# Graph attention on 8192 nodes: attention four steps behind the comparison in place of five, the shared column spread after the search of words

## The chip, the cores and the metric

The kernel runs on one core of one Trainium2 chip. The metric is the time of one execution on the device in microseconds (us); lower is better.

## The reference

x is 8192 x 128, adj is 8192 x 8192 with a 1 at about one place in 2048 (four edges in a row on average), and there are four heads of 32 features.

```
h = relu(layernorm(x))
wh = h @ weight                       # 8192 x 4 heads x 32
logit_parent, logit_child = wh . a_src, wh . a_dst      # 8192 x 4
e = leaky_relu(logit_parent[i] + logit_child[j], 0.2)
att = softmax(where(adj[i, j] > 0, e, -9e15), over j)
out = x + sum over j of att[i, j] * wh[j]
```

## The kernel before

A first stage makes a table in device memory, 8193 rows of 132 floats: the 128 features of wh and the four child logits of each node, and a mean row. Then the adjacency is read once, 256 MB in 64 tiles of 128 rows. Its rows have so few edges that the kernel finds the places of the ones, gathers the table's rows for them, and does the softmax on what it gathered.

A tile goes through the engines in steps of a loop. The constants at the top say how many steps behind the comparison each part runs. For the tile whose comparison is in step 0:

- Step 0: SyncE has loaded its 128 x 8192 floats as four chunks of 1 MB into `adj_ring`, which holds eight chunks (`load_tile`, L399). ScalarE turns chunks 0 and 2 into 0 and 1 with a Sign (L544) and a Relu (L550), VectorE chunks 1 and 3 with a comparison (`convert`, L749). A chunk's place is loaded again when it was read.
- Step 1: TensorE packs the 8192 columns into 1024 words per row, eight bits and the position as one exact float (`begin_words` L1200, `pack` L1211).
- Step 2: VectorE searches the words: `find_words` (four maxima, L784), `find_codes` (L789), the largest 16 codes (L795 to L803), and from these the indices of the edges (`make_index`, L843). A row has five places of its own (OWN). Rows with more edges send the surplus to other partitions, one each; TensorE and ScalarE move the record (`sum_begin` L1220, `keep_begin` L604, `record_edges` L1226, `keep_record` L608). When the index is ready, GpSimd starts the gathers: first one for the surplus edges of the tile before (`fetch_edge`, L502), then five for the tile's own places (L496), one column of 128 rows each.
- Step 3: `take_surplus` (L817) puts the surplus edge of each partition into the index of that step. So the edge gather of a tile is issued when the index of the next tile is made, in step 3.
- Step ATTENDED, 5 before the change: VectorE does the softmax. `spread_child_out` (L861) takes the child logits of the edge gather, `make_to_row` (L867) makes the matrix that sends them back, TensorE returns them to their row (`return_child`, L1233), and then come `add_logits` (L875), `add_more_logits` (L881), `leak_logits` (L887), `mask_logits` (L892), `find_max` (L897), `shift_logits` (L902), an exponential on ScalarE (L617), `sum_exps` (L907), `invert_sums`, `make_shares` (L916), `pick_shares` (L921, after `send_shares` on TensorE, L1239), and `multiply` (L933 and L937).
- Step SUMMED, 6 before: TensorE adds the six products and x (`add_up`, L1245, L1248, L1249); ScalarE keeps the sum (`keep_out`, L621). SyncE sends finished tiles out in parcels.

The order within a step is written by hand, as calls in `step` of each engine (L942 on VectorE, L1252 on TensorE, L624 on ScalarE), and semaphores tie the engines together. Within a step VectorE does one instruction of the softmax of one tile and one of the search of another in turn, so that each fills the wait for the result of the one before. The wait at the head of `spread_child_out` is this:

```
def spread_child_out(t, k, before):
    dve.wait_ge(edge_gathered[k], 16 * before + 16)
```

## Time and profile before

| | |
|---|---|
| Median of 3 runs | 778.25 us (777.6 to 778.36) |
| The profiled execution | 777.24 us, of which the span of the trace is 775.4 us |
| VectorE (DVE) busy | 670.4 us, 86% |
| TensorE (PE) matmuls busy | 563.2 us, 73% |
| ScalarE (ACT) busy | 561.6 us, 72% |
| GpSimd (POOL) busy | 453.2 us, 58% |
| DMA | 299.09 MB, mean 386 GB/s |
| Mean granted clock of TensorE | 0.823 |

Times are microseconds from the start of the span, and durations of single instructions also microseconds where the timeline is shown. Engines are PE (TensorE), DVE (VectorE), ACT (ScalarE), POOL (GpSimd) and SP (SyncE), whose own queue is SPq. "Issue to landing" is the time from the start of the instruction that issues a DMA to the semaphore that tells of its end. An instruction of VectorE starts while the one before it drains, so starts lie closer together than the durations.

### The profile page before, as it was taken

How to read it: one execution, taken by the hardware profiler on the slowest of the kernel's cores; microseconds unless marked ns; L12 is line 12 of the kernel's file. 1: busy time of each engine (PE TensorE's matmuls, PEld its weight loads, DVE VectorE, ACT ScalarE, POOL GpSimd, SP SyncE). 2: the span in 40 equal slices, each digit the busy share in tenths (PEclk: the TensorE clock that was granted, in tenths of full speed). 3: DMA queues.
4: the chain of work that ended last, by engine and by line, in shares of the span. 5: the costliest groups of instructions: out<-in, count | busy, mean ns of one | idle time of the engine just before them, and what ended most of it. 6: DMA issues, size and time to landing. Idle time of an engine off the chain costs nothing.

```text
span 775.4 us, 12750 instructions
## 1 busy us (share of the span) xinstructions
PE 563.2 (73%) x2710; PEld 367.9 (47%) x2757; DVE 670.4 (86%) x2670; ACT 561.6 (72%) x679; POOL 453.2 (58%) x397
## 2 busy tenths in 40 slices
PE   0586578777787778777777777877778777877775
PEld 0572235444454444455445444545445444445544
DVE  8835899989989988998999998999899898899875
ACT  1799987777777876777776876778777787677610
POOL 3002576666665766667666576667665776666661
PEclk9989788878887887887887887887888788788876
DMA  8987999999999999999999999999999999999820
GB/s 327 412 305 292 417 411 411 413 416 415 414 413 415 416 416 413 414 415 416 415 414 414 419 412 416 415 414 416 415 414 414 415 415 416 414 415 415 331 56 20
DMA packets 53315, 299.09 MB, mean 386 GB/s; under 512 B 11071, under 2 KB 12735, under 8 KB 20530
## 3 DMA queue, kind: packets, MB, share of 16 engines
q1 hardware_dynamic: 41010, 281.36, 88.6%
q0 software_dynamic: 12288, 17.55, 6.4%
q8 instruction: 5, 0.08, 0.0%
q14 instruction: 12, 0.10, 0.0%
HBM read 298.78 MB, written 8.52 MB: 396 GB/s over the span
## 4 chain that ended last, share of the span: by engine, by line
PE 33%; DMA 31%; DVE 13%; ACT 11%; issue 9%; POOL 1%; DVEq 1%; ACTq 0%; SPq 0%; POOLq 0%
DMA adj_ring<-in_adj_dram 31%; PE words L1211 13%; PE summed L1248 8%; ACT edge L544 5%; PE words L1200 4%; DVE edge L749 3%; ACT edge L550 3%; DVE work L933 3%; PE small L1233 2%; PE summed L1245 2%; PE summed L1249 2%; DVE work L867 1%; DVE share_more L921 1%; PE words L1173 1%; DVE work L937 1%
## 5 line engine op out<-in xcount | busy, mean ns | idle before, releaser
L496 POOL DMA_INDIRECT near_all<-table,index x320 | 369.8, 1156 | 161.2 <-issue 161.2
L1211 PE MATMUL words<-edge,eye_bits 128*128 128x512 bf16 x978 | 265.5, 410 | 10.4 <-ACT edge L550 5.7
L544 ACT ACTIVATE edge<-adj_ring 128x2048 bf16<-128x2048 f32 x128 | 243.7, 1905 | 6.6 <-DMA adj_ring<-in_adj_dram 5.4
L550 ACT ACTIVATE edge<-edge 128x2048 bf16<-128x2048 bf16 x128 | 244.4, 1910 | 4.0
L1211 PEld LDWEIGHTS words<-edge,eye_bits 128*128 128x128 bf16 x1024 | 102.7, 114 | 147.7 <-issue 64.9
L749 DVE TENSOR_SCALAR edge<-adj_ring 128x2048 bf16<-128x2048 f32 x128 | 158.0, 1235 | 8.6 <-DMA adj_ring<-in_adj_dram 8.6
L502 POOL DMA_INDIRECT near_all<-table,index x64 | 76.5, 1196 | 143.9 <-issue 109.2
L1233 PE MATMUL small<-child_more,work 128*128 128x44 f32 x128 | 29.9, 327 | 152.1 <-DVE work L867 152.1
L1248 PE MATMUL summed<-work,eye 128*128 128x128 f32 x640 | 127.9, 373 | 1.2 <-DVE work L937 1.2
L1248 PEld LDWEIGHTS summed<-work,eye 128*128 128x128 f32 x640 | 118.3, 279 | 1.4 <-DVE work L937 1.4
L1233 PEld LDWEIGHTS small<-child_more,work 128*128 128x128 f32 x128 | 23.3, 228 | 156.5 <-DVE child_more L861 156.5
L604 ACT ACTIVATE found<-small 128x1 f32<-128x1 f32 x64 | 10.9, 171 | 118.1 <-PE small L1220 118.1
L784 DVE MAX8 found<-words 128x8 int32<-128x256 f32 x256 | 91.1, 418 | 4.9 <-PE words L1211 3.5
L1200 PE MATMUL words<-pos_row,pos_weight 64*128 64x512 bf16 x128 | 59.8, 565 | 0.7 <-ACT parent L563 0.7
L933 DVE TENSOR_TENSOR work<-near_all,share 128x640 f32<-128x640 f32 x64 | 52.3, 817 | 0.0
L617 ACT ACTIVATE expd<-logit 128x64 f32<-128x64 f32 x64 | 16.4, 256 | 46.6 <-DVE logit L902 46.6
L921 DVE SCALAR_TENSOR_TENSOR share_more<-slot_of,edge_record,small 128x44 f32<-128x44 f32 x64 | 16.6, 260 | 30.9 <-PE small L1239 30.9
L849 DVE TENSOR_SCALAR work<-place,found 128x128 f32<-128x128 f32 x64 | 22.1, 345 | 19.8 <-ACT found L604 18.2
L1249 PE MATMUL summed<-work 128*128 128x128 f32 x128 | 38.8, 405 | 0.0
L1245 PE MATMUL summed<-x_all,eye 128*128 (+1 forms) x128 | 37.0, 378 | 0.0
L1249 PEld LDWEIGHTS summed<-work 128*128 128x128 f32 x128 | 34.0, 325 | 0.0
L1220 PEld LDWEIGHTS small<-found,before 128*128 128x128 f32 x128 | 24.3, 194 | 18.9 <-DVE used L807 10.4
(103 smaller groups left out, 765.8 us busy)
## 6 DMA issues: line engine op xcount, KB each, us to landing
adj_ring<-in_adj_dram SPq DMA_DIRECT2D x256, 1024.0 KB, 18.7
near_all<-table,index POOLq DMA_INDIRECT x384, 5.6
table<-near_all SPq DMA_DIRECT2D x4, 1056.0 KB, 5.2
x_all<-in_x_dram SPq DMA_DIRECT2D x4, 1024.0 KB, 10.2
out_dram<-x_all SPq DMA_DIRECT2D x3, 1024.0 KB, 17.9
out_dram<-x_all SPq DMA_DIRECT2D x1, 512.0 KB, 23.3
out_dram<-x_all SPq DMA_DIRECT2D x1, 256.0 KB, 2.0
out_dram<-x_all SPq DMA_DIRECT2D x4, 64.0 KB, 1.6
```

The costliest lines, as they stand in the source:

```text
L496: pool.indirect_dma_start(near[k][:, s, :], None, table, bass.IndirectOffsetOnAxis(ap=index[k][:, s:s + 1].bitcast(U32), axis=0), bounds_c ...
L502: pool.indirect_dma_start(near[of][:, OWN, :], None, table, bass.IndirectOffsetOnAxis(ap=index[k][:, SLOTS:DECODED].bitcast(U32), axis=0), ...
L544: nc.scalar.activation(edge[b][:, q * CHUNK:(q + 1) * CHUNK], adj_ring[:, b * CHUNKS + q, :], ACT.Sign) \
L550: nc.scalar.activation(edge[b][:, q * CHUNK:(q + 1) * CHUNK], edge[b][:, q * CHUNK:(q + 1) * CHUNK], ACT.Relu).then_inc(edges_by_scalar, 1)
L749: nc.vector.tensor_scalar(edge[b][:, q * CHUNK:(q + 1) * CHUNK], adj_ring[:, s, :], 0.0, None, ALU.is_gt).then_inc(edges_by_vector, 1)
L784: done = nc.vector.max(words_found[b][:, 8 * f:8 * f + 8], words[b][:, f * QUARTER:(f + 1) * QUARTER])
L933: nc.vector.tensor_tensor(product[b][:, 0:OWN, :].rearrange("p s (h f) -> p s h f", h=H), near[k][:, 0:OWN, 0:D].rearrange("p s (h f) -> p ...
L1200: nc.tensor.matmul(words[b][:, h * BANK:(h + 1) * BANK], pos_weight[:], pos_row[:, h * BANK:(h + 1) * BANK], start=True, stop=False)
L1211: done = nc.tensor.matmul(words[b][:, h * BANK:(h + 1) * BANK], eye_bits[:, c, :], edge[b][:, at:at + BANK], start=False, stop=(c == BITS ...
L1233: nc.tensor.matmul(child_back, to_row[k % 2], child_more[:].rearrange("p s h -> p (s h)"), start=True, stop=True).then_inc(child_returned, 1)
L1248: nc.tensor.matmul(summed[b][:, 0:D], eye[:], product[b][:, s, :], start=False, stop=False)
L1249: nc.tensor.matmul(summed[b][:, 0:D], to_row[b], product[b][:, OWN, :], start=False, stop=True) \
```

## The change

Attention of a tile runs four steps behind its comparison (ATTENDED 4), and its sum and what is kept of it follow one step later as before (SUMMED and KEPT 5). In VectorE's step `spread_child_out` moves from the head of the step to behind `find_words`; each later instruction of the softmax up to `shift_logits` moves one place down among those of the search. In TensorE's step `add_up` of the tile before comes ahead of `return_child`.

```diff
--- before.py
+++ after.py
@@ -46,9 +46,9 @@
     PACKED = 1
     LISTED = 2
     TAKING = 3
-    ATTENDED = 5
-    SUMMED = 6
-    KEPT = 6
+    ATTENDED = 4
+    SUMMED = 5
+    KEPT = 5
     PIECES = 4
     SET = TILES // PIECES
     GROUP = 4
@@ -950,37 +950,38 @@
                 converting = is_tile(t) and not (isinstance(t, int) and t < 2)
                 finding, taking, attending = is_tile(listed), is_tile(taken_of), is_tile(attended)
                 if attending:
-                    spread_child_out(attended, ak, before)
                     make_to_row(attended, ak)
                 if taking:
                     take_surplus(taken_of, tk, fb)
                 if finding:
                     find_words(listed, fb)
                 if attending:
-                    add_logits(attended, ak, before)
+                    spread_child_out(attended, ak, before)
                 if finding:
                     find_codes(listed, fb)
                 if attending:
-                    add_more_logits(attended)
+                    add_logits(attended, ak, before)
                 if finding:
                     find_first8(listed, fb)
                 if attending:
-                    leak_logits(attended)
+                    add_more_logits(attended)
                 if finding:
                     remove_first8(listed, fb)
                 if attending:
-                    mask_logits(attended, ak)
+                    leak_logits(attended)
                 if finding:
                     find_next8(listed, fb)
                 if attending:
-                    find_max(attended)
+                    mask_logits(attended, ak)
                 if finding:
                     count_surplus(listed, fb)
                     mark_lone(listed, fb)
                 if attending:
-                    shift_logits(attended)
+                    find_max(attended)
                 if finding:
                     place_lone(listed, fb)
+                if attending:
+                    shift_logits(attended)
                 if finding or taking:
                     split_codes(listed, fb, fk)
                 if attending:
@@ -1254,10 +1255,10 @@
                 listed, fk, _ = at(i, r, LISTED)
                 attended, ak, _ = at(i, r, ATTENDED)
                 added, dk, _ = at(i, r, SUMMED)
+                if is_tile(added):
+                    add_up(added, dk % 2)
                 if is_tile(attended):
                     return_child(attended, ak)
-                if is_tile(added):
-                    add_up(added, dk % 2)
                 if is_tile(packed):
                     begin_words(packed, nk % 2)
                     pack(packed, nk % 2, (0, 1))
```

On VectorE, inside the loop, this stood around the border of two steps before (L937 is the last instruction of a step; L861 is `spread_child_out`, L867 `make_to_row`, L817 `take_surplus`, L784 `find_words`, L789 `find_codes`):

```order
L937 TENSOR_TENSOR work<-near_all,share_edge 128x128 [waits edge_share_made]
L861 SCALAR_TENSOR_TENSOR child_more<-slot_of,edge_record,near_all 128x44 [waits edge_gathered1]
L867 TENSOR_SCALAR work<-place_one,edge_record 128x128 [waits tile_summed]
L817 SCALAR_TENSOR_TENSOR chosen,found<-slot_of,edge_record 128x11 [waits edge_recorded]
L336 REGISTER_ALU [waits ends_kept]
L784 MAX found<-words 128x8 [waits words_packed]
L784 MAX found<-words 128x8 x3
L875 ISA [waits gathered1]
L875 TENSOR_TENSOR logit<-near_all,parent 128x20
L789 TENSOR_TENSOR codes<-found,bit_mask 128x256 [waits words_read]
```

and this stands there now:

```order
L937 TENSOR_TENSOR work<-near_all,share_edge 128x128 [waits edge_share_made]
L867 TENSOR_SCALAR work<-place_one,edge_record 128x128 [waits tile_summed]
L817 SCALAR_TENSOR_TENSOR chosen,found<-slot_of,edge_record 128x11 [waits edge_recorded]
L784 MAX found<-words 128x8 [waits ends_kept,words_packed]
L784 MAX found<-words 128x8 x3
L861 SCALAR_TENSOR_TENSOR child_more<-slot_of,edge_record,near_all 128x44 [waits edge_gathered1]
L789 TENSOR_TENSOR codes<-found,bit_mask 128x256 [waits words_read]
L875 ISA [waits gathered1]
L875 TENSOR_TENSOR logit<-near_all,parent 128x20
L795 MAX found<-codes 128x8 [waits codes_made]
```

The spreading (L861) has gone from the second row to the sixth, behind the four maxima, and its wait for `edge_gathered` with it.

Later in the same step, before, from the mark of lone rows (L811) to the index (L843):

```order
L811 TENSOR_SCALAR lone<-found 128x1
L902 TENSOR_TENSOR logit<-logit,row_max 128x64 [waits row_max_made]
L822 TENSOR_TENSOR found<-found,lone 128x1 [waits lone_made]
L829 CAST code_int<-found 128x17 [waits taken_made,top_final]
L830 TENSOR_SCALAR code_exp<-found 128x17
L833 TENSOR_SCALAR far<-found 128x16
L907 TENSOR_REDUCE exp_sum<-expd 128x4 [waits exp_made]
L838 SCALAR_TENSOR_TENSOR code_or<-code_int,code_exp 128x17 [waits code_split]
L912 RECIPROCAL exp_inv<-exp_sum 128x4 [waits exp_summed]
L843 TENSOR_SCALAR index<-code_or 128x17 [waits code_joined]
```

and now:

```order
L811 TENSOR_SCALAR lone<-found 128x1
L897 TENSOR_REDUCE row_max<-logit 128x4 [waits logit_masked]
L822 TENSOR_TENSOR found<-found,lone 128x1 [waits lone_made]
L902 TENSOR_TENSOR logit<-logit,row_max 128x64 [waits row_max_made]
L829 CAST code_int<-found 128x17 [waits taken_made,top_final]
L830 TENSOR_SCALAR code_exp<-found 128x17
L833 TENSOR_SCALAR far<-found 128x16
L907 TENSOR_REDUCE exp_sum<-expd 128x4 [waits exp_made]
L838 SCALAR_TENSOR_TENSOR code_or<-code_int,code_exp 128x17 [waits code_split]
L912 RECIPROCAL exp_inv<-exp_sum 128x4 [waits exp_summed]
L843 TENSOR_SCALAR index<-code_or 128x17 [waits code_joined]
```

`shift_logits` (L902) has changed places with `place_lone` (L822), and `find_max` (L897) now stands between L811 and L822. The index (L843) still comes behind `sum_exps` (L907), which waits for the exponential.

On TensorE, at the border of two steps, before (L1226 `record_edges`, L1233 `return_child`, L1245 to L1249 `add_up`, L1200 `begin_words`):

```order
L1226 MATMUL small<-found,work 128x14 [waits begin_kept,to_edge_made]
L1233 MATMUL small<-child_more,work 128x44 [waits to_row_made,child_spread_out]
L1245 MATMUL summed<-x_all,eye 128x128
L1248 MATMUL summed<-work,eye 128x128 [waits product_made]
L1248 MATMUL summed<-work,eye 128x128 x4
L1249 MATMUL summed<-work 128x128
L1200 MATMUL words<-pos_row,pos_weight 128x512 [waits words_read]
L1200 MATMUL words<-pos_row,pos_weight 128x512
```

and now, with every line number one higher:

```order
L1227 MATMUL small<-found,work 128x14 [waits begin_kept,to_edge_made]
L1246 MATMUL summed<-x_all,eye 128x128 [waits out_staged]
L1249 MATMUL summed<-work,eye 128x128 [waits product_made]
L1249 MATMUL summed<-work,eye 128x128 x4
L1250 MATMUL summed<-work 128x128
L1234 MATMUL small<-child_more,work 128x44 [waits to_row_made,child_spread_out]
L1201 MATMUL words<-pos_row,pos_weight 128x512 [waits words_read]
L1201 MATMUL words<-pos_row,pos_weight 128x512
```

`return_child` (now L1234) has gone behind the six products of `add_up`.

## Rows read from the trace of the kernel before

**Rows 1.** Page, part 2: what the DMA engines moved in 40 equal slices of the span

```profile
GB/s 327 412 305 292 417 411 411 413 416 415 414 413 415 416 416 413 414 415 416 415 414 414 419 412 416 415 414 416 415 414 414 415 415 416 414 415 415 331 56 20
```

**Rows 2.** Loads of the adjacency (L399), 90 to 720 us, issue to landing

```profile
DMA to landing us min/median/max: 11.6/18.9/20.9
```

**Rows 3.** Waits, 100 to 715 us: total us, times, longest us

```profile
PE small L1233 <- DVE work L867: 140.0, 57, 3.4
...
DVE edge L749 <- DMA adj_ring<-in_adj_dram: 8.4, 23, 1.1
```

**Rows 4.** Timeline, one step of the loop: start, us, engine, line, operation, tiles, count

```profile
716.92 0.17 DVE L843 TENSOR_SCALAR index<-code_or 128x17 int32<-128x17 int32 x1
...
718.12 1.21 POOL L502 DMA_INDIRECT near_all<-table,index  x1 [2.59 <-issue]
...
722.23 0.26 DVE L861 SCALAR_TENSOR_TENSOR child_more<-slot_of,edge_record,near_all 128x44 f32<-128x44 f32 x1
...
722.75 1.42 DVE L784 MAX8 found<-words 128x8 int32<-128x256 f32 x4
...
724.09 0.16 DVE L875 TENSOR_TENSOR logit<-near_all,parent 128x20 f32<-128x20 f32 x1
724.21 0.42 DVE L789 TENSOR_TENSOR codes<-found,bit_mask 128x256 int32<-128x256 int32 x1
...
726.65 0.22 DVE L902 TENSOR_TENSOR logit<-logit,row_max 128x64 f32<-128x64 f32 x1
726.78 0.16 DVE L822 TENSOR_TENSOR found<-found,lone 128x1 f32<-128x1 f32 x1
...
727.21 0.26 DVE L907 TENSOR_REDUCE exp_sum<-expd 128x4 f32<-128x64 f32 x1
...
727.59 0.17 DVE L843 TENSOR_SCALAR index<-code_or 128x17 int32<-128x17 int32 x1
```

**Rows 5.** Edge gathers (L502): of 300 to 400, at 84.5, 92 to 104, at 758 us

```profile
DMA to landing us min/median/max: 5.5/5.6/5.7
DMA to landing us min/median/max: 6.1/6.1/6.1
DMA to landing us min/median/max: 6.0/6.3/6.6
DMA to landing us min/median/max: 2.4/2.4/2.4
```

**Rows 6.** Timeline: an index early in the loop, and one followed by a late gather

```profile
186.57 0.17 DVE L843 TENSOR_SCALAR index<-code_or 128x17 int32<-128x17 int32 x1
...
272.27 0.17 DVE L843 TENSOR_SCALAR index<-code_or 128x17 int32<-128x17 int32 x1
275.62 1.55 POOL L502 DMA_INDIRECT near_all<-table,index  x1 [3.85 <-issue]
```

**Rows 7.** Timeline, the fourth step: index of tile 1, edge gather of tile 0, next search

```profile
83.49 0.18 DVE L843 TENSOR_SCALAR index<-code_or 128x17 int32<-128x17 int32 x1
...
84.54 1.13 POOL L502 DMA_INDIRECT near_all<-table,index  x1 [5.72 <-DVE index L843]
...
88.93 0.42 DVE L789 TENSOR_TENSOR codes<-found,bit_mask 128x256 int32<-128x256 int32 x1
```

**Rows 8.** Timeline, TensorE at the start of a step with the clock low

```profile
722.83 0.63 PE L1233 MATMUL small<-child_more,work 128*128 128x44 f32 x2 [2.52 <-DVE work L867]
...
723.82 2.34 PE L1248 MATMUL summed<-work,eye 128*128 128x128 f32 x10
...
725.95 0.63 PE L1249 MATMUL summed<-work 128*128 128x128 f32 x2
```

**Rows 9.** Timeline of the end: index of tile 63, its edge gather and spreading

```profile
748.62 0.17 DVE L843 TENSOR_SCALAR index<-code_or 128x17 int32<-128x17 int32 x1
...
758.04 1.00 POOL L502 DMA_INDIRECT near_all<-table,index  x1 [0.30 <-issue]
...
763.01 0.26 DVE L861 SCALAR_TENSOR_TENSOR child_more<-slot_of,edge_record,near_all 128x44 f32<-128x44 f32 x1
```

## The prediction, made before the changed kernel had run

> **What bounds the kernel now.** I read four views. The page's slices first: from the fifth to the 37th the DMA engines move 411 to 419 GB/s, the same whatever the engines do [rows 1]. Then the loads of the adjacency: between 90 and 720 us no chunk landed earlier than 11.6 us after its issue, and half of them later than 18.9 us [rows 2]. A chunk of 1 MB at 415 GB/s takes 2.5 us, so several chunks are always in line: the transfers never run dry, and their pace, one tile in (727.59 - 186.57)/50 = 10.82 us [rows 4, 6], is the pace of the loop. Third, the waits: VectorE waited only 8.4 us for chunks in all, 23 times [rows 3]. So it is hardly faster than the transfers. What it loses, the ring of eight chunks (21.6 us deep) hides at first, and what it can't win back later is paid at the end, when the last chunks have landed and the last tiles still have to be worked off.
>
> Fourth, the timeline of a step, for the edge gather, whose landing the softmax waits for. The index starts at 716.92 and GpSimd's edge gather at 718.12, 1.20 us later [rows 4]. It lands 5.5 to 5.7 us after that start while chunks stream [rows 5]; I take 5.65. So it has landed 6.85 us after the index. Before the change the spreading (L861) that needs it comes a whole step later, and no row of waits names it.
>
> **The change part by part.**
>
> *The wait at the spreading.* Now the spreading of a tile stands in the step behind the one that issues its gather. In the shown step the search of words starts at 722.75 and the codes at 724.21; with the spreading gone from 722.23 and L875 from 724.09, the new place is reached at about 723.9, 7.0 us after the index [rows 4]. That is as late as the landing. But this step, like nearly every one, had TensorE in it: TensorE waited 2.5 us a step for the head of VectorE's step (140.0 us in 57) [rows 3], and the change starts it earlier, so VectorE comes to the new place sooner, I estimate at 6.0 to 6.6 us, and stands there until 6.85. The gather becomes a link of a loop: index, gather, spreading, search, next index. Its length: 1.20 + 5.65 to the landing; 0.20 from the spreading to the codes (L861 to L867 in the old order took 0.17, and a little for the wait); from the codes to the index 727.59 - 724.21 = 3.38 [rows 4]; and 0.25 for the new order. Sum 10.68 us.
>
> *The 0.25.* The exponential's result is read (L907) 0.56 us after `shift_logits` starts (726.65 to 727.21), and just then VectorE gets there anyway [rows 4]. Now the shift stands behind L822 and behind the maximum, which starts later too; I put the shift 0.25 us later against the codes, and L907 and the index with it. From nothing (the gaps swallow it) to 0.3 is possible.
>
> *TensorE.* `add_up` first means that its start waits for the multiplication alone, no more for L861 and L867. From that start to the end of `add_up` it needs 2.8 us with the clock low (723.82 to 726.58) [rows 8]; the spreading ends about as late, so `return_child` follows at once. Then TensorE's chain to `send_shares` is shorter than VectorE's road to it, except with the clock low, when 0.3 us is left over. I estimate that for one step of six, so 0.05 us a step: the loop is 10.73 us.
>
> *Late gathers.* Three of the edge gathers started 3.35 us after the index, as at 275.62 after 272.27 [rows 6], and landed 0.35 us slower too. Before, nobody waited. Now each costs 2.15 + 0.35 = 2.5 us, together 7.5 us.
>
> *The first steps.* Before, they ran faster than the transfers, to work off the tiles that had landed: ten steps from 83.49 to 186.57, 103.1 us [rows 6, 7]. The gather of tile 0 starts at 84.54 and lands at 90.6, but the codes were started at 88.93 [rows 7], so there already is a wait of 1.9 us. Ten steps of 10.73, with 1.7 us for the slower landings of the first three gathers (6.1, 6.0 and 6.6) [rows 5] and 0.4 off for their quicker starts, are 108.6 us: **+5.5**.
>
> *The next 50 steps.* 50 x 10.73 + 7.5 = 544.0 against 541.0 us [rows 4, 6]: **+3.0**. The ring covers this for the transfers: a delay of 8.5 us is less than the 11.6 us of the shortest line [rows 2], so the last chunk lands when it did, and the gathers stay slow until then. The last one or two gathers before 727.59 + 8.5 then find empty queues (2.4 us in place of 5.65, [rows 5]) but VectorE needs 6 us by itself: **-0.8**.
>
> *The end.* Two steps without chunks to wait for, in which TensorE starts some 0.4 us earlier: **-0.7**. Then what the change saves: one step of softmax alone. But not a whole one. The edge gather of tile 63 stands on GpSimd behind the one of tile 62 and five others: it starts 758.04 - 748.62 = 9.42 us after the index and lands 2.4 us later, at 760.44. The spreading stood at 763.01 [rows 9] and now follows the landing: -2.57, and -0.2 because TensorE has nothing else then: **-2.8**. The fetches of GpSimd, not VectorE, are late next.
>
> The sum: 5.5 + 3.0 - 0.8 - 0.7 - 2.8 = **+4.2 us**, and 777.24 + 4.2 = 781.4 for the profiled execution. The median is 1.0 us above that execution, so 782.4 us. ScalarE costs nothing: its 561.6 us of work are 8.8 us a tile, inside 10.7; were VectorE faster than that, ScalarE would be next. SyncE issues the parcels behind the chunks, before and now, and GpSimd's six gathers a tile keep their order.
>
> **A rule against the landing.** The rows show 5.65 us from issue to landing with chunks streaming and 2.4 without [rows 5]. The Trainium skill, "DMA: Bandwidth & Descriptors", section "Anatomy of one DMA — SWDGE (gpsimd) path", fits 2.0 us and the bytes at 436 GB/s; for 128 rows of 528 bytes that is an estimate of 2.2 us. By it nobody would wait for the edge gather in the loop, and the result would be the first rival's. The trace agrees with it only where the queues are empty.
>
> **The rivals.**
>
> 1. *The loop wins back what it loses; faster.* If the loop of the gather is 10.6 us or less (0.25 for the order and 0.05 for TensorE left out give 10.38), VectorE gains 0.2 us or more a step on the transfers and has caught up by the last chunk. Only the end is left: -0.7 - 2.8, so 778.25 - 3.5 = 774.7 us. For it: both small terms are estimates, and 60 steps multiply each; TensorE's wait at the head of the step goes. Against it: 1.20, 5.65 and 3.38 are read from rows, and the late gathers come anyway. Deciding point: 0.1 us a step.
> 2. *Level.* The loop is 10.65: 60 x 0.08 = 4.8 us of the sum go, and the median stays within 0.2% (1.6 us, about what a measurement of this kernel can tell from no change).
> 3. *TensorE joins the loop; slower by more.* With the clock low `return_child` comes 0.3 us late in every step and `add_more_logits` (L881) waits. If it is so in all 50 steps, not in one of six, 50 x 0.3 x 5/6 = 12 us more: 794 us. For it: the clock is low through the start of the shown step [rows 8]. Against it: the granted mean is 0.823, and TensorE idles less at the head.
>
> **How the numbers follow.** My forecast, the gather as a link of the loop that is a little longer than a tile's transfers, has 0.50, with 780 to 788 for itself; level 0.12; rival 1 0.26; rival 3 0.12. Slower by over 0.2% is 0.50 + 0.12 = 0.62, the same 0.12, faster 0.26. The range goes from rival 1's 774.5 to 791, short of rival 3's full price.
>
> **What would show it.** Right: a row of waits at L861 for the gather, 0.3 to 0.8 us in most steps, in all 20 to 50 us; VectorE's waits for chunks nearly gone after the first steps; steps of about 10.7 us with three near 13; the index of tile 63 about 7 us later than 748.62; and the spreading of tile 63 directly behind its landing. Wrong: no wait at L861, or VectorE waiting for chunks in the second half as before; then the end alone counts. If L881 waits in most steps, it is rival 3.

## The result, and the profile after

The changed kernel takes 800.12 us (median of 6 runs, 792.64 to 803.54) against 778.04 us for the one before in the same comparison (6 runs, 777.52 to 779.79): a ratio of 1.027, 95% interval 1.0235 to 1.0305. It is slower, as forecast, but by 22 us where 4.2 were worked out, and outside the range given. Its runs also spread over 11 us, those of before over 2. The profiled execution took 802.36 us, its span 800.5 us, 25.1 us more than the 775.4 of before.

From the page of the changed kernel: what the DMA engines moved in 40 slices, the two lines of the chain that ended last (by engine, by line), the group of the spreading (busy us, mean ns, then idle before it and the releaser), and the loads with their time to landing.

```profile
GB/s 328 400 283 300 418 412 416 411 408 414 413 408 414 415 375 408 413 402 406 411 409 412 408 349 409 408 390 406 405 414 393 329 389 410 394 399 401 295 51 16
...
DMA 31%; DVE 28%; PE 16%; issue 14%; ACT 8%; POOL 1%; POOLq 1%; DVEq 1%; ACTq 1%; SPq 0%
DMA near_all<-table,index 30%; PE words L1212 8%; ACT edge L544 4%; DVE found L784 3%; DVE codes_left L799 3%; DVE found L803 2%; DVE found L795 2%; DVE codes L789 2%; PE words L1201 2%; DVE edge L749 2%; ACT edge L550 2%; DVE exp_sum L907 1%; ACT expd L617 1%; PE small L1234 1%; PE summed L1249 1%
...
L861 DVE SCALAR_TENSOR_TENSOR child_more<-slot_of,edge_record,near_all 128x44 f32<-128x44 f32 x64 | 16.8, 263 | 53.2 <-DMA near_all<-table,index 53.1
...
adj_ring<-in_adj_dram SPq DMA_DIRECT2D x256, 1024.0 KB, 9.2
```

[Rows 1] had 411 to 419 GB/s in every slice of the loop. Now slices fall to 375, 349 and 329: the transfers have too little in line at times, and no longer set the pace. The chain of waits goes through the gathers for 30% of the span, and the spreading (L861) stands 53.1 us for its gather, in a row that did not exist before.

Loads of the adjacency in the changed kernel, 90 to 730 us, the view of [rows 2]:

```profile
DMA to landing us min/median/max: 4.9/9.2/13.9
```

The median is 9.2 us where it was 18.9: at 2.5 us a chunk between three and four in line, and at times two. Waits of the changed kernel, 100 to 740 us (total us, times, longest), the view of [rows 3]:

```profile
PE summed L1249 <- DVE work L937: 80.4, 58, 1.7
...
DVE child_more L861 <- DMA near_all<-table,index: 46.0, 40, 4.0
...
PE small L1234 <- DVE child_more L861: 41.2, 42, 4.6
...
DVE share_more L921 <- PE small L1240: 14.5, 20, 1.3
DVE work L849 <- ACT found L604: 8.0, 18, 0.6
```

VectorE's waits for chunks (L749) are gone. TensorE's wait at `return_child`, 140.0 us in [rows 3], is 41.2, and since `add_up` now comes first it waits there for the last product, 80.4 us. In 22.5 us VectorE waits for TensorE: directly for `send_shares` (L921), and for the `found` that ScalarE copies from TensorE's sum (L849). These two waits are not new. The kernel before has them at the same two places, 38.7 us in all, in rows of the view of [rows 3] that are not among those shown there:

```profile
DVE share_more L921 <- PE small L1239: 26.3, 56, 0.5
...
DVE work L849 <- ACT found L604: 12.4, 9, 1.5
```

What is new is how they fall: before, 0.5 us at L921 in nearly every step and more than 1 us at L849 in eight of the fifty steps counted below; now up to 1.25 us at L921 and 0.6 at L849, nearly always together.

The timeline of the changed kernel: index of tile 1, then of tiles 11 and 61, where [rows 7], [rows 6] and [rows 4] show 83.49, 186.57 and 727.59.

```profile
85.10 0.18 DVE L843 TENSOR_SCALAR index<-code_or 128x17 int32<-128x17 int32 x1
...
195.72 0.17 DVE L843 TENSOR_SCALAR index<-code_or 128x17 int32<-128x17 int32 x1
...
755.25 0.17 DVE L843 TENSOR_SCALAR index<-code_or 128x17 int32<-128x17 int32 x1
```

With them the 25.1 us of the two profiled executions divide:

| stretch | before | after | difference | predicted |
|---|---|---|---|---|
| start to tile 1's index | 83.49 | 85.10 | +1.6 | 0 |
| ten steps | 103.1 | 110.6 | +7.5 | +5.5 |
| fifty steps | 541.0 | 559.5 | +18.5 | +3.0 |
| from there to the end | 47.8 | 45.3 | -2.5 | -4.3 |

The +1.6 is ahead of anything that the change touches; the other kernels below reach that index between 82.9 and 85.3 us.

The fifty steps are of three kinds, sorted by what their spreading waited for (counts and means over the 50, against 10.82 us each):

| kind | steps | mean us | together |
|---|---|---|---|
| gather started 3.35 us after the index | 3 | 14.24 | +10.3 |
| waited for its gather | 29 | 10.80 | -0.7 |
| spreading came later than the landing, TensorE being late | 18 | 11.32 | +9.0 |

One step of each kind. First a late gather:

```profile
282.11 0.17 DVE L843 TENSOR_SCALAR index<-code_or 128x17 int32<-128x17 int32 x1
...
285.46 1.87 POOL L502 DMA_INDIRECT near_all<-table,index  x1 [4.35 <-issue]
...
292.15 0.27 DVE L861 SCALAR_TENSOR_TENSOR child_more<-slot_of,edge_record,near_all 128x44 f32<-128x44 f32 x1 [4.01 <-DMA near_all<-table,index]
...
295.96 0.17 DVE L843 TENSOR_SCALAR index<-code_or 128x17 int32<-128x17 int32 x1
```

The edge gather starts 3.35 us after the index, the spreading waits 4.01 us for it, and the step is 13.85 us long. Then TensorE in the changed kernel, the pack of one step (336 to 343) and of the next (347 to 352):

```profile
336.06 1.03 PE L1201 MATMUL words<-pos_row,pos_weight 64*128 64x512 bf16 x2
337.02 3.60 PE L1212 MATMUL words<-edge,eye_bits 128*128 128x512 bf16 x8
340.41 0.42 PE L1221 MATMUL small<-found,before 128*128 128x1 f32 x2
340.70 1.79 PE L1212 MATMUL words<-edge,eye_bits 128*128 128x512 bf16 x4
342.32 0.32 PE L1240 MATMUL small<-share,work 128*128 128x44 f32 x2
...
347.63 0.60 PE L1201 MATMUL words<-pos_row,pos_weight 64*128 64x512 bf16 x2
348.17 1.90 PE L1212 MATMUL words<-edge,eye_bits 128*128 128x512 bf16 x8
349.90 0.28 PE L1221 MATMUL small<-found,before 128*128 128x1 f32 x2
350.04 1.02 PE L1212 MATMUL words<-edge,eye_bits 128*128 128x512 bf16 x4
351.19 0.42 PE L1240 MATMUL small<-share,work 128*128 128x44 f32 x2
```

and VectorE meanwhile:

```profile
338.96 0.17 DVE L843 TENSOR_SCALAR index<-code_or 128x17 int32<-128x17 int32 x1
...
341.08 0.34 DVE L849 TENSOR_SCALAR work<-place,found 128x128 f32<-128x128 f32 x1 [0.57 <-ACT found L604]
342.68 0.26 DVE L921 SCALAR_TENSOR_TENSOR share_more<-slot_of,edge_record,small 128x44 f32<-128x44 f32 x1 [1.25 <-PE small L1240]
...
346.97 0.25 DVE L861 SCALAR_TENSOR_TENSOR child_more<-slot_of,edge_record,near_all 128x44 f32<-128x44 f32 x1
...
350.79 0.17 DVE L843 TENSOR_SCALAR index<-code_or 128x17 int32<-128x17 int32 x1
```

The eight matmuls took 3.60 us with the clock at its lower level, 1.90 at the upper: the granted clock was 0.50 from 336.06 to 340.40 us and 1.00 from 347.63 to 350.00, which is 1.2 and 2.4 GHz. `send_shares` behind them comes 6.3 us after the first matmul of its step's words in the one and 3.6 in the other. VectorE loses 0.57 and 1.25 us, reaches the spreading 8.0 us after the index, about 1 us later than gathers mostly land, and the step is 11.83 us long. Of the fifty packs of eight 19 ran wholly at the lower level. One of those fell into a step with a late gather; the other 18 are exactly the 18 steps of the table's last row. In the kernel before, none of the same fifty packs took longer than 2.8 us. There the lower level fell on `add_up` and `begin_words`, as in [rows 8]: the granted clock was 0.50 from 722.80 to 727.60 us.

The 29 steps that waited for their gather add up by themselves, in means: 1.18 us from the index to the gather's start, 5.79 from there to the spreading, 3.83 from there to the next index, 10.80 in all. In the three with a late start the parts are 3.39, 7.04 and 3.81.

The end of the changed kernel, to [rows 9]: index instruction one step after tile 63's, edge gather of tile 63, its spreading, its last product.

```profile
781.16 0.18 DVE L843 TENSOR_SCALAR index<-code_or 128x17 int32<-128x17 int32 x1
...
784.51 0.99 POOL L502 DMA_INDIRECT near_all<-table,index  x1 [2.60 <-issue]
...
786.97 0.27 DVE L861 SCALAR_TENSOR_TENSOR child_more<-slot_of,edge_record,near_all 128x44 f32<-128x44 f32 x1 [3.35 <-DMA near_all<-table,index]
...
792.21 0.28 DVE L937 TENSOR_TENSOR work<-near_all,share_edge 128x128 f32<-128x128 f32 x1
```

### The profile page after: what moved, and what is told of

Same layout as the page of the kernel before. It is cut to its first block, busy times and chain, and to the rows that moved or that the text cites. A ratio compares the mean times of both kernels' runs of the same rounds, so it can differ in the third digit from the quotient of the medians.

```text
span 800.5 us, 12726 instructions
## 1 busy us (share of the span) xinstructions
PE 583.2 (73%) x2756; PEld 349.9 (44%) x2757; DVE 665.6 (83%) x2670; ACT 554.8 (69%) x679; POOL 451.4 (56%) x397
## 3 DMA queue, kind: packets, MB, share of 16 engines
q0 software_dynamic: 12288, 17.55, 6.5%
## 4 chain that ended last, share of the span: by engine, by line
DMA 31%; DVE 28%; PE 16%; issue 14%; ACT 8%; POOL 1%; POOLq 1%; DVEq 1%; ACTq 1%; SPq 0%
DMA near_all<-table,index 30%; PE words L1212 8%; ACT edge L544 4%; DVE found L784 3%; DVE codes_left L799 3%; DVE found L803 2%; DVE found L795 2%; DVE codes L789 2%; PE words L1201 2%; DVE edge L749 2%; ACT edge L550 2%; DVE exp_sum L907 1%; ACT expd L617 1%; PE small L1234 1%; PE summed L1249 1%
## 5 line engine op out<-in xcount | busy, mean ns | idle before, releaser
L1212 PE MATMUL words<-edge,eye_bits 128*128 128x512 bf16 x1024 | 292.4, 428 | 3.4 <-ACT edge L550 3.4
L1249 PE MATMUL summed<-work,eye 128*128 128x128 f32 x640 | 113.9, 339 | 85.8 <-DVE work L937 85.8
L502 POOL DMA_INDIRECT near_all<-table,index x64 | 78.0, 1220 | 170.5 <-issue 124.6
L1212 PEld LDWEIGHTS words<-edge,eye_bits 128*128 128x128 bf16 x1024 | 106.5, 118 | 139.8 <-issue 76.2
L749 DVE TENSOR_SCALAR edge<-adj_ring 128x2048 bf16<-128x2048 f32 x128 | 156.6, 1224 | 0.0
L1249 PEld LDWEIGHTS summed<-work,eye 128*128 128x128 f32 x640 | 98.7, 238 | 98.1 <-DVE work L937 98.0
L784 DVE MAX8 found<-words 128x8 int32<-128x256 f32 x256 | 91.1, 419 | 3.8 <-PE words L1212 3.5
L1234 PE MATMUL small<-child_more,work 128*128 128x44 f32 x128 | 32.5, 348 | 48.6 <-DVE child_more L861 48.1
L861 DVE SCALAR_TENSOR_TENSOR child_more<-slot_of,edge_record,near_all 128x44 f32<-128x44 f32 x64 | 16.8, 263 | 53.2 <-DMA near_all<-table,index 53.1
L1234 PEld LDWEIGHTS small<-child_more,work 128*128 128x128 f32 x128 | 24.5, 239 | 61.5 <-DVE child_more L861 61.1
L1201 PE MATMUL words<-pos_row,pos_weight 64*128 64x512 bf16 x128 | 47.2, 456 | 0.7 <-ACT parent L563 0.7
L604 ACT ACTIVATE found<-small 128x1 f32<-128x1 f32 x64 | 10.3, 161 | 46.3 <-PE small L1221 45.8
L1227 PE MATMUL small<-found,work 128*128 128x14 f32 x128 | 23.5, 259 | 24.9 <-DVE work L854 24.9
L1227 PEld LDWEIGHTS small<-found,work 128*128 128x128 f32 x128 | 19.6, 192 | 50.4 <-DVE work L854 50.0
L1240 PEld LDWEIGHTS small<-share,work 128*128 128x128 f32 x128 | 21.8, 196 | 33.6 <-DVE share L916 29.3
L1246 PE MATMUL summed<-x_all,eye 128*128 (+1 forms) x128 | 30.8, 323 | 2.7 <-issue 2.7
```

What stands on the lines that cost most here:

```text
L502: pool.indirect_dma_start(near[of][:, OWN, :], None, table, bass.IndirectOffsetOnAxis(ap=index[k][:, SLOTS:DECODED].bitcast(U32), axis=0), ...
L749: nc.vector.tensor_scalar(edge[b][:, q * CHUNK:(q + 1) * CHUNK], adj_ring[:, s, :], 0.0, None, ALU.is_gt).then_inc(edges_by_vector, 1)
L784: done = nc.vector.max(words_found[b][:, 8 * f:8 * f + 8], words[b][:, f * QUARTER:(f + 1) * QUARTER])
L1201: nc.tensor.matmul(words[b][:, h * BANK:(h + 1) * BANK], pos_weight[:], pos_row[:, h * BANK:(h + 1) * BANK], start=True, stop=False)
L1212: done = nc.tensor.matmul(words[b][:, h * BANK:(h + 1) * BANK], eye_bits[:, c, :], edge[b][:, at:at + BANK], start=False, stop=(c == BITS ...
L1227: nc.tensor.matmul(edge_sent, to_edge[k], carried[k % 2], start=True, stop=True) \
```

## The experiments

Fifteen more kernels ran. Ratios are to the kernel before; its median in these comparisons was 778.0 to 778.9 us. "Step" is the mean over the fifty steps from tile 11's index to tile 61's.

| kernel | us, median (range, runs) | ratio, 95% interval | step |
|---|---|---|---|
| before | | | 10.82 |
| after | 800.12 (792.64-803.54, 6) | 1.0270, 1.0235-1.0305 | 11.19 |
| e1 depth alone | 873.95 (871.03-876.87, 2) | 1.1224, 1.1189-1.1260 | 12.36 |
| e2 order alone | 783.27 (782.54-784.17, 5) | 1.0062, 1.0049-1.0076 | 10.84 |
| e3 landed gather | 776.25 (774.39-778.22, 10) | 0.9974, 0.9961-0.9988 | 10.84 |
| e4 words begun first | 803.88 (802.61-808.83, 5) | 1.0347, 1.0323-1.0370 | 11.22 |
| e5 after, gather later | 870.05 (869.08-871.01, 2) | 1.1170, 1.1135-1.1205 | 12.27 |
| e6 before, gather later | 778.77 (777.64-780.84, 10) | 1.0001, 0.9986-1.0016 | 10.82 |
| e8 order alone, end kept | 776.42 (775.27-779.14, 10) | 0.9978, 0.9963-0.9992 | 10.85 |
| e9 after, end kept | 798.39 (792.45-802.92, 6) | 1.0258, 1.0216-1.0300 | 11.09 |
| e10 after, one product | 803.08 (802.26-805.49, 4) | 1.0310, 1.0287-1.0334 | 11.27 |
| e11 after, short pack | 780.28 (779.36-782.21, 10) | 1.0028, 1.0014-1.0042 | 10.76 |
| e12 after, four gathers | 786.67 (784.32-789.83, 4) | 1.0090, 1.0062-1.0117 | 10.94 |
| e13 before, short pack | 765.55 (764.72-765.86, 4) | 0.9831, 0.9816-0.9846 | 10.66 |
| e14 after, short and four | 770.38 (768.69-774.20, 5) | 0.9886, 0.9871-0.9902 | 10.66 |
| v1 own index | 774.98 (773.10-776.38, 6) | 0.9947, 0.9927-0.9967 | 10.84 |
| v3 own index, old order | 776.35 (775.34-777.68, 7) | 0.9972, 0.9961-0.9983 | 10.83 |

**The two halves of the change.** e1 has the new depth with every order as before, so the spreading asks for its gather at the head of the step; e2 has the new orders at the old depth.

```diff
 # e1, on before; e2 does the reverse on after
-    ATTENDED = 5
-    SUMMED = 6
-    KEPT = 6
+    ATTENDED = 4
+    SUMMED = 5
+    KEPT = 5
```

> Attention four steps behind, every order as in the kernel before: the spreading stands at the head of VectorE's step, return_child ahead of add_up. Theory (the edge gather has become a link of the loop): the landing, 6.85 us after the index, is now followed by spreading, to_row, take_surplus, the search and the codes, 2.0 us, and 3.4 us to the next index, so a step is 12.3 us and 60 steps are 88 us longer than 10.82 each: about 860 us, with over 60 us of waits for the gather at L861. Rival (it is the new order, not the depth, that costs): below 790 us, few waits at L861.

> The new orders on VectorE and TensorE, but attention five steps behind as before. Theory: the gather has landed a step before it is read, so nothing waits at L861, the loop keeps the pace of the transfers (10.82 us a step), and the time is that of the kernel before within 2 us, 776 to 780 us. Rival (the order costs by itself: L902 one place later, return_child behind add_up): 60 steps of 0.1 to 0.3 us more, 784 to 796 us, with waits at L881 or L907.

Waits of e1, 100 to 715 us:

```profile
DVE child_more L861 <- DMA near_all<-table,index: 65.9, 50, 5.6
```

Every step waits. The loop by [rows 4] is 1.20 + 5.65 + (727.59 - 722.23) = 12.21 us, and three late gathers of 2.5 us add 0.15 a step: 12.36, as measured, though the two parts each missed a little and made up for it (47 steps on time took 12.15 us, the three late ones 15.53). The gather is a link of the loop. e2 missed its expectation. Its loop keeps the pace of the transfers, but it is 5 us slower, all of it at the end. Timeline of e2 there, VectorE and then TensorE:

```profile
758.20 0.26 DVE L861 SCALAR_TENSOR_TENSOR child_more<-slot_of,edge_record,near_all 128x44 f32<-128x44 f32 x1
...
761.39 0.20 DVE L881 TENSOR_TENSOR logit<-small,parent 128x44 f32<-128x44 f32 x1 [2.84 <-PE small L1234]
```

```profile
758.14 2.50 PE L1249 MATMUL summed<-work,eye 128*128 128x128 f32 x10 [0.95 <-DVE work L937]
760.43 0.63 PE L1250 MATMUL summed<-work 128*128 128x128 f32 x2
760.86 0.49 PE L1234 MATMUL small<-child_more,work 128*128 128x44 f32 x2
```

When nothing is searched any more, VectorE is at `add_more_logits` at once and waits 2.84 us for `return_child`, which stands behind `add_up`. These steps take 7.6 to 7.8 us; before, they took 6.0 (the last products of tiles 61 and 62 start at 756.79 and 762.81).

e8 is e2, and e9 the changed kernel, with the old order of the two where no tile is packed:

```diff
+                if is_tile(attended) and not is_tile(packed):
+                    return_child(attended, ak)
                 if is_tile(added):
                     add_up(added, dk % 2)
-                if is_tile(attended):
+                if is_tile(attended) and is_tile(packed):
                     return_child(attended, ak)
```

> The new orders with attention five steps behind (783.3 us), but in the last steps, in which TensorE has nothing more to pack, return_child ahead of add_up as before. Theory (the new order costs only at the end, where a step of softmax alone waits for add_up before its child logits come back, 7.6 us in place of 6.0): four such steps, 6 us less, 776 to 778.5 us. Rival (the order costs within the loop): 782 us or more.

> The changed kernel with return_child ahead of add_up in the last steps, in which TensorE packs nothing. Theory: the loop is untouched, and the end, three steps of softmax almost alone, is 3 to 5 us shorter: 795 to 797.5 us. Rival (the gather of tile 63, not TensorE, sets the end): less than 2 us shorter, 798 to 800 us.

In e8 the same wait is 0.66 us:

```profile
756.73 0.20 DVE L881 TENSOR_TENSOR logit<-small,parent 128x44 f32<-128x44 f32 x1 [0.66 <-PE small L1234]
```

The steps take 5.4 to 6.1 us, the 5 us are back, and the median is 2 us below the kernel before. e9 missed its expectation; it is its rival that came true. The median gains 1.7 us, inside the spread of either kernel: there the edge gather of tile 63 (start 778.60, landing 781.09, spreading 781.11) sets the end.

**Is it the wait for the gather?** e3 is the changed kernel, but the spreading reads a column of the tile's own gathers, which landed a step ago, and the edge gather is waited for only before the last product. Its child logits for surplus edges are those of the first own edge.

```diff
-                dve.wait_ge(edge_gathered[k], 16 * before + 16)
+                dve.wait_ge(gathered[k], 16 * OWN * before + 16 * OWN)
...
-                                               edge_begin[k], near[k][:, OWN:FETCHED, D:ROW].to_broadcast([P, MORE, H]),
+                                               edge_begin[k], near[k][:, 0:1, D:ROW].to_broadcast([P, MORE, H]),
...
+                dve.wait_ge(edge_gathered[k], 16 * before + 16)
```

> The changed kernel, but the spreading reads the first own place, which landed 4 us or more earlier, and the edge gather is waited for only at the last product (L937's place), 4 us later in the step; the child logits of surplus edges are another row's. Theory: without that wait the gather is no link of the loop and only the shorter end is left: 773 to 778 us, TensorE-bound steps vanish too, since they are made up for by the transfers' pace. Rival (TensorE with its clock low makes the steps long by itself, gather or not): 785 us or more, with VectorE's waits at L921 over 15 us.

776.25 us: all of the loss has gone with this one wait. Waits of e3, 100 to 715 us:

```profile
DVE edge L749 <- DMA adj_ring<-in_adj_dram: 22.4, 37, 1.2
DVE logit L881 <- PE small L1235: 15.2, 30, 0.6
DVE share_more L921 <- PE small L1241: 8.7, 14, 1.1
DVE work L849 <- ACT found L604: 3.1, 5, 0.6
```

VectorE waits for TensorE here too, 27.0 us at three places, and then for chunks: the transfers are the pace again. But only 11.8 us of it are at L921 and L849, where the changed kernel has 22.5, and only five of the fifty steps have both waits, where the changed kernel has 18 late ones. So e3 shows that the whole loss goes with the wait for the gather, and not what 18 such steps would cost without it. That a few of them cost nothing is seen in e8 and v1: seven and eight of their fifty steps are 11.5 to 11.7 us long with both waits, about 0.6 and 0.6 to 1.1 us, and their mean steps stay at 10.85 and 10.84 us. In the profiled executions, packs that ran wholly at the lower level number none in the kernel before and in e1, six in e2, seven in e8, eight in v1, two in e3, 19 in the changed kernel and 24 in e5. Neither half of the change alone makes them so many.

**How steep is it?** e5 puts the edge gather behind the first of the five own gathers, so that it starts 2.65 us after the index in place of 1.20; e6 does that to the kernel before.

```diff
+                if is_tile(t):
+                    fetch(t, k, range(0, 1))
                 if not (isinstance(t, int) and t == 0):
...
-                    fetch(t, k)
+                    fetch(t, k, range(1, OWN))
```

> The changed kernel with the edge gather behind the first own gather on GpSimd, so issued 1.3 us later in each step. Theory (the gather is a link of the loop, one for one): steps that waited for it grow by 1.3 us, the others by 0.6, so 50 to 75 us more: 850 to 875 us. Rival (the landing is only now and then the last): below 830 us.

> The kernel before with the same: the edge gather behind the first own gather, 1.3 us later. Theory: five steps behind, it has 8 us or more to spare, so nothing changes, 777 to 780 us. Rival (the order of the gathers matters by itself): over 783 us.

+70 us for 1.45 us on the gather in one kernel, 1.1 us a step; nothing in the other.

**TensorE's part.** e4 puts `begin_words` ahead of `return_child`, so that the pack starts earlier. e10 adds one of the five own products instead of five. e11 leaves out the four matmuls of chunk 1, so its words lack those columns; e13 does that to the kernel before.

```diff
 # e4
                     add_up(added, dk % 2)
+                if is_tile(packed):
+                    begin_words(packed, nk % 2)
...
-                    begin_words(packed, nk % 2)
 # e10
-                for s in range(OWN):
+                for s in range(1):
 # e11, e13
-                    for k in range(PER_CHUNK):
+                    for k in range(0 if q == 1 else PER_CHUNK):
```

> The changed kernel with begin_words ahead of return_child on TensorE, so that 0.6 to 1.0 us of TensorE's work is done while the spreading waits. Theory with TensorE as the second cause (18 of 50 steps waited for it, 9 us together): these steps shrink by 0.3 to 0.6 us, 5 to 9 us in all, 791 to 796 us. Rival (the gather alone sets every step): 798 to 802 us as it was.

> The changed kernel with TensorE adding only one of the five own products, 8 of 14 matmuls of add_up left out, 1.0 to 1.9 us of TensorE's time a step. Theory with TensorE at its low clock as the second cause: the 18 steps in 50 in which VectorE waited for TensorE fall to a few, the loop's mean step goes from 11.19 to about 11.0 us (gather and late gathers stay), and with a shorter end the time is 786 to 793 us. Rival (the gather alone): the loop as it was, 797 to 800 us, of which the end gives 1 to 3.

> The changed kernel without the four packing matmuls of chunk 1, which stand between return_child and send_shares on TensorE: 0.9 us less there with the clock high and 1.7 with it low. Theory (second cause: TensorE's chain from the spreading to send_shares with the clock low, not TensorE's work in general): the 18 steps in 50 in which VectorE came late to L861 because of L921 fall to 5 or fewer, the steps that wait for the gather stay at 10.8 us, the late gathers stay, so the mean step is 11.0 us and the time 788 to 794 us. Rival (such steps come from elsewhere, the landing or VectorE): unchanged, 797 us or more.

> The kernel before without the four packing matmuls of chunk 1. Theory (TensorE costs only where the gather holds the quick steps): five steps behind, the loop has the pace of the transfers either way, 10.82 us a step; only the last steps are a little shorter: 774 to 779 us. Rival (those matmuls cost time by themselves): 770 us or less.

e4 missed: the steps in which TensorE made the spreading late fell from 18 to 7, but 40 steps now waited for the gather and took 11.08 us, and now L881 waits for `return_child`, 12.7 us in all, behind the spreading and inside the loop of the gather. e10 missed, and in the wrong direction: with four products fewer, TensorE's late steps rose from 18 to 26, its mean granted clock fell from 0.852 to 0.805, and VectorE waited 26.2 us for `send_shares`:

```profile
DVE share_more L921 <- PE small L1240: 26.2, 41, 1.3
```

Less work for TensorE at another place is no cure here. e11 shortens the pack itself, and TensorE's late steps fall to 3; 44 steps wait for the gather and take 10.62 us. But e13 shows that e11 is no clean test. Fewer columns also mean fewer edges found: the gathers move 13.42 MB in place of 17.55, and the kernel before gains 13 us from it, its pace being 10.66 us. Both missed their expectations: e11 is 8 us below its range, and for e13 the rival came true. Against the pace of e13 e11 loses 0.10 us a step (10.76), where the changed kernel loses 0.37 (11.19 against 10.82). How the 0.43 between e11 and the changed kernel divides is therefore an estimate only, from the kinds of steps. 18 late steps of 11.32 us in place of 10.80 are 9.4 us in fifty, 0.19 a step. The rest goes with gathers that land sooner: 5.62 us from start to spreading in place of 5.79 where they are waited for, and 5.91 in place of 7.04 behind a late start.

**The late gathers.** e12 issues four own gathers a tile in place of five (the fifth place is not fetched, its old content is used); e14 is e11 and e12 together.

```diff
-                for s in range(OWN):
+                for s in range(OWN - 1):
...
-                dve.wait_ge(gathered[k], 16 * OWN * before + 16 * OWN)
+                dve.wait_ge(gathered[k], 16 * (OWN - 1) * before + 16 * (OWN - 1))
```

> The changed kernel without the gather of the fifth own place, so that GpSimd issues five gathers a tile. The edge gathers of tiles 18, 33, 48 and 63 started 3.35 us after the index in every kernel so far, fast or slow, 15 tiles or 90 gathers apart. Theory (a late start comes every 90 gathers, wherever it falls): with five a tile it falls on number 113, 203, 293, 383, which are own gathers that nobody waits for in time; no edge gather starts late, the loop loses the 10 us of the three late ones, and the time is 788 to 793 us. Rival (it belongs to the tile number or to time): edge gathers late as before, 797 us or more.

> The changed kernel without the four packing matmuls of chunk 1 and without the gather of the fifth own place. Theory (gather loop 10.6 us, TensorE and late gathers are all that stood above it): mean step 10.6 us or the pace of the transfers, which is 10.7 with less to gather, and the shorter end shows: 768 to 775 us. Rival (something else in the loop is left): 778 us or more.

In e12, a little below its range, no edge gather starts late any more, and the step falls to 10.94 us (39 steps with the gather last 10.86, the other 11 last 11.24): -12.5 us in 50 steps, of which the late starts were 10.3. But the steps with TensorE late have also fallen, from 18 to 11. e14 has neither kind of bad step, and its fifty steps reach 10.66 us, the length of e13's. That doesn't make the shorter depth free. In e14 46 of the fifty still wait for the gather, at 10.67 us, so this is its gather loop and not a pace of the transfers; and a kernel five steps behind with both cuts, whose pace would be the one to compare with, was not run. What e14 is slower than e13 lies, in the profiled executions, ahead of these steps: its ten steps from tile 1's index take 109.8 us, e13's 100.3, while from tile 61's index to the end e14 is 1.4 us shorter. The first steps, in which tiles have piled up and the transfers don't set the pace, keep the full price of the gather.

**A version that is faster than both.** The surplus edges are in the index one step too late only because they share an instruction with the next tile's. v1 makes their index apart, by four small instructions of VectorE that stand between the four maxima of `find_words`, directly behind `take_surplus`; GpSimd then issues the edge gather without waiting for the next tile's index. The rest is as changed, with e9's end. v3 has the same at depth 4 with the orders of before.

```diff
+            def split_edge(t, b):
+                dve.wait_ge(taken_made, t + 1)
+                nc.vector.tensor_copy(edge_int[:], taken[b])
...
+            def index_edge(t, k):
+                dve.wait_ge(edge_joined, t + 1)
+                nc.vector.tensor_scalar(edge_index[k][:], edge_or[:], float(-(EXP_ONE << POS_BITS)), None, ALU.add) \
+                    .then_inc(edge_index_ready, 1)
...
-                wait_apart(pool, index_ready, t + 1)
...
                 if not (isinstance(t, int) and t == 0):
+                    wait_apart(pool, edge_index_ready, t)
+                    wait_apart(pool, product_made, t - LISTS)
                     fetch_edge(k, (k - 1) % LISTS)
                 if is_tile(t):
+                    wait_apart(pool, index_ready, t + 1)
```

> Attention four steps behind, but the surplus edge gets an index of its own, made by four small instructions of VectorE among the four maxima of the search, 5 us ahead of the step's index, and GpSimd starts the edge gather when it has done the five gathers before; return_child ahead of add_up in the last steps. Theory (the lateness of the edge gather is what costs): it lands about 3 us earlier, before the spreading is reached, waits at L861 are below 10 us in all, the loop keeps 10.82 us a step, and the shorter end shows: 770 to 776 us. Rival (VectorE's 0.3 us more a step count): 780 us or more.

> Attention four steps behind with an index of its own for the surplus edge, and the orders of the kernel before: the spreading at the head of VectorE's step, return_child ahead of add_up throughout. Theory: the edge gather lands about 4.1 us after the index and the head of the step is reached at 4.3 us or later, so it is waited for little except after late starts; 773 to 777 us. Rival (the head is too early by 0.5 us or more in quick steps, and these are held again): 780 us or more.

Timeline of v1 (its lines shifted: L509 the edge gather, L870 the index, L888 the spreading):

```profile
402.92 1.00 POOL L509 DMA_INDIRECT near_all<-table,edge_index  x1 [0.30 <-issue]
...
404.68 0.17 DVE L870 TENSOR_SCALAR index<-code_or 128x17 int32<-128x17 int32 x1
...
411.79 0.25 DVE L888 SCALAR_TENSOR_TENSOR child_more<-slot_of,edge_record,near_all 128x44 f32<-128x44 f32 x1
```

The gather starts 1.8 us ahead of the index instead of 1.2 behind it, so it has 8.9 us to land. In all of v1 the spreading waited for it once, 0.9 us. At 774.98 us it is 4 us faster than before (by its ratio, half a per cent) and 25 faster than the change; v3 is 2 us faster than before, and its interval overlaps v1's a little. Both keep before's length of a step, 10.84 and 10.83 us: the transfers set it, and what is gained lies at the end. e8, five steps behind, gains 2 us there as well, by its order alone.

## Why the prediction went as it did

**Right: the gather as a link of the loop.** The wait for the edge gather appears at the spreading, 53.1 us in all, just over the 20 to 50 named (0.7 to 1.2 us in a step on time, where 0.3 to 0.8 were). e1, e3, e5 and e6 show it as a link of the loop from four sides. The landing was taken as 5.65 us; between 300 and 400 us the changed kernel's rows have 5.6 (5.5 to 5.9), but over all 29 steps that waited it was 5.79 to the spreading. The Trainium skill, "DMA: Bandwidth & Descriptors", section "Anatomy of one DMA — SWDGE (gpsimd) path", gives 2.0 us and the bytes at 436 GB/s, an estimate of 2.2 us here. The trace agrees only at the end, with 2.4 to 2.6 us. The 0.25 for the new order was right too: from the spreading to the index the changed kernel takes 3.81 us (292.15 to 295.96), with 0.20 + 3.38 + 0.25 = 3.83 predicted. And a step that waits for its gather is 10.80 us long, predicted 10.68; the landing makes the difference. Over the 29 steps that is 3.4 us more than the sum had.

**Wrong: "*TensorE*", 0.05 us a step.** This is the step that failed, and the largest part of the miss: +9.0 us in fifty steps where the term gave 2.5. I had read the clock's price on `add_up`, and thought that what TensorE loses is only what it lags VectorE by in one step of six, 0.3 us. But the pack of eight matmuls, 1.7 us slower at the lower level, stands ahead of `send_shares` and of the record, for which VectorE waits before the spreading. It happened in 18 of 50 steps, and a step took 11.32 us. The prediction had no wait at L921 or L849 in its loop at all, though the trace of before shows 38.7 us of them; it read its waits for chunks, 8.4 us, as the measure of how nearly VectorE keeps up. That the pack would run wholly at the lower level could not be read from that trace, in which none did.

**Wrong with it: 10.82 as a length.** The prediction compared its loop of 10.73 with the "10.82 us" of a tile, as if each step of before were that long. In before, 15 of the same 50 steps were 10.5 us or shorter and 8 longer than 11.5:

```profile
164.38 0.17 DVE L843 TENSOR_SCALAR index<-code_or 128x17 int32<-128x17 int32 x1
...
167.36 0.35 DVE L849 TENSOR_SCALAR work<-place,found 128x128 f32<-128x128 f32 x1 [1.50 <-ACT found L604]
...
176.32 0.17 DVE L843 TENSOR_SCALAR index<-code_or 128x17 int32<-128x17 int32 x1
```

These are two indices of the kernel before, 11.94 us apart; the next is at 186.57 [rows 6], 10.25 us later. Between the two VectorE waited 1.50 us for TensorE's sum, and each of the eight long steps has such a wait, of 1.2 to 1.5 us. So steps with TensorE late were there before, eight and not 18, and quick ones repaid them while the ring bridged the gap. The gather is a floor under the quick steps: after the change none is 10.5 or shorter, and 11 are longer than 11.5. Nothing repays them any more. e8 and v1, with seven and eight such steps and no floor, lose nothing in the loop. Rival 1 asked if the loop wins back what it loses, and its deciding point of 0.1 us a step was set against the mean only. Its own figure also has a slip: 10.73 without the 0.25 and the 0.05 is 10.43, not 10.38.

**Undersized: the late gathers and the first steps.** Three late gathers came, as named, and cost 10.3 us, not 7.5: the steps were 14.24 us long, as these gathers took 7.04 us to the spreading where 6.0 were put. The first ten steps cost 7.5, not 5.5. The index of tile 63, one of the signs named, came 24.6 us later and not 7.

**Wrong: the end.** -4.3 became -2.5. Two steps without chunks went better than thought (17.93 us from tile 61's index to tile 63's, 21.03 before: -3.1 against -1.5). The saved half step of -2.8 did not come. The edge gather of tile 63 was itself one of the late ones, 3.35 us behind its index instruction; it started 11.3 us after tile 63's index, not 9.4. The order with `add_up` first also stretches softmax-alone steps, as e2 shows. And after the last product TensorE, at the lower clock, was done 1.3 us later than before (3.20 us from 792.21, against 1.88 from 768.45).

**Rival 3**, TensorE joins the loop, put it at L881. Its price, 12 us, is near what TensorE cost, by luck: its place was wrong, as L881 does not appear among the waits. TensorE comes in at L849 and L921 instead.

**What stays open.** Why the lower level of the clock fell on the pack 19 times in the changed kernel; why its runs spread over 11 us (the count of slow packs may differ from run to run, which one profile cannot tell); and what makes a gather start late. The 9.0 us of TensorE come from sorting the steps by what they waited for; no kernel here takes TensorE's late steps away and leaves the rest as it is.

## What to carry to other kernels

When transfers set the pace, the mean step hides a mix of quick and slow steps, and the slack is what the quick ones win back: a wait that puts a floor just under the mean takes all of it, so compare a new loop with the distribution of steps and not with their mean. Price a latency as a loop, from the instruction that starts it back to the next of its kind, and if it is close to the pace, start it earlier (an index of its own) instead of asking for it later. When an order is changed for the full loop, look at the steps that fill and drain it, where other work no longer covers a wait.

## What the runs showed of the hardware

- In each of the eleven kernels with six gathers a tile whose edge gather is the first behind the index, those of tiles 18, 33 and 48, 90 gathers apart, started 3.34 to 3.53 us after the index in place of 1.03 to 1.20. The one of tile 63 did so where it wasn't held by the gathers ahead of it, as in the changed kernel. In e5 and e6, where an own gather goes first, gather 113 was late in the same way (3.37 us), and at the next two places the second gather came 1.5 to 1.6 us behind the first in place of 0.30. With five a tile (e12, e14) none came so late.
- The same gather of 128 rows lands 5.5 to 5.9 us after its start while chunks stream (changed kernel, 300 to 400 us), and 2.4 to 2.6 us when the queues are empty. The three that started late in the changed kernel were used 6.5 to 7.9 us after their start.
- With less work for TensorE the granted clock was lower: e10, with four of five own products left out, had a mean of 0.803 to 0.807 in its four runs, the changed kernel 0.841 to 0.869 in its six. 27 of the fifty packs ran wholly at the lower level against 19.
